# Four-layer graph network on one core: deeper adjacency ring, more first-layer blocks computed during the load, leaky rectifier moved to ScalarE

## The edit

The ring of adjacency pieces has six slots where it had four; the two new ones lie in the part of `feat` that holds the projected rows of the last two chunks, so that the next to last chunk of columns uses five slots, and the last four. 31 blocks are computed in the load where 26 were, 33 behind it where 38 were. The sums of row chunks 2, 3 and 4 are each saved once (before: 0 twice, 3 once), and one saved part is moved to another place once the load is done. Behind the sums, the leaky rectifier runs on ScalarE (Prelu) where VectorE had it, and the staging of groups 4 and 5 of layer 1 stands before the last square root, not behind it. VectorE changes several diagonal blocks with one instruction where it used one for each.

```diff
-    NQ = 4
+    NQ = 6
-    SLOT = [6, 0, 2, 6, 4, 0, 2, 6]
+    SLOT = [0, 2, 6, 0, 2, 4, 6, 2]
...
-        piece = words(work, 0, NQ * PANELS * CH).rearrange("p (q j n) -> p q j n", q=NQ, j=PANELS)
+        piece = [words(t, lo, PANELS * CH).rearrange("p (j n) -> p j n", j=PANELS)
+                 for t, lo in ((work, 0), (work, 1024), (work, 2048), (work, 3072),
+                               (feat, (NC - 1) * TPC * F), (feat, (NC - 2) * TPC * F))]
+        part4, part_moved = (words(work, lo, TPC * F).rearrange("p (t f) -> p t f", t=TPC) for lo in (0, 1024))
...
-                         3: [(2, 0), (2, 1), (0, 2), (1, 2)],
-                         4: [(2, 2), (0, 3), (1, 3)],
-                         5: [(2, 3), (3, 0), (3, 1), (3, 2), (3, 3)],
-                         6: [(3, 4), (1, 4), (2, 4), (0, 4), (1, 5)],
-                         7: [(0, 5), (2, 5), (4, 0), (4, 1), (4, 2)]}
-        AFTER_LOAD = [(4, 3), (4, 4), (4, 5), (4, 6), (1, 6), (2, 6), (0, 6), (0, 7), (1, 7), (2, 7), (3, 5), (3, 6), (3, 7),
-                      (4, 7)] + [(i, j) for i in (5, 6, 7) for j in range(NC)]
+                         3: [(2, 0), (2, 1), (2, 2), (0, 2), (1, 2)],
+                         4: [(3, 0), (3, 1), (3, 2), (3, 3), (0, 3), (1, 3)],
+                         5: [(4, 0), (4, 1), (4, 2), (4, 3), (4, 4), (0, 4)],
+                         6: [(5, 0), (5, 1), (5, 2), (1, 4), (0, 5), (1, 5)],
+                         7: [(5, 3), (5, 4), (0, 6), (1, 6)]}
+        AFTER_LOAD = [(5, 5), (5, 6), (0, 7), (1, 7), (5, 7)] + [(2, j) for j in range(3, NC)] \
+            + [(3, j) for j in range(4, NC)] + [(4, j) for j in range(5, NC)] + [(i, j) for i in (6, 7) for j in range(NC)]
...
+        LAST = (NC - 1) * GROUPS
+        def piece_slot(n):
+            if n < LAST - GROUPS:
+                return n % NQ
+            return (1, 2, 3, 4, 5)[(n - LAST + GROUPS) % 5] if n < LAST else (2, 3, 4, 1)[(n - LAST) % 4]
...
-                    n = c * GROUPS + g - NQ
+                    n = piece_before(c * GROUPS + g)
                     sp.wait_ge(cast_act if by_act(n) else cast_dve, casts_of(n))
                     load_piece(c, g)
...
-                    if c == 5 and g == 0:
-                        act.wait_ge(blk_used, PART0_SUMMED)
-                        copy(part0, ...).then_inc(half_saved, 1)
-                    if c == 6 and g == 4:
-                        act.wait_ge(blk_used, PART3_SUMMED)
-                        copy(part3[:, :, :], ...).then_inc(half_saved, 1)
+                    if (c, g) in ((4, 1), (5, 1), (6, 1)):
+                        part, summed_at = {4: (part3, PART2_SUMMED), 5: (part0, PART3_SUMMED), 6: (part4, PART4_SUMMED)}[c]
+                        act.wait_ge(blk_used, summed_at)
...
+                        copy(part[:, :, :], ps[:, 4:6, :].rearrange("p b (t f) -> p (b t) f", t=2)).then_inc(half_saved, 1)
+            def leaky(c):
+                for t in range(TPC):
+                    act.wait_ge(linear_ready, c * TPC + t + 1)
+                    nc.scalar.activation(hs32[:, t % 2, :], hs32[:, t % 2, :], ACT.Prelu, alpha=SLOPE)\
+                      .then_inc(out_used[0], 1)
...
-                    for c, m in enumerate((24, 32, 40, 48, 56, 64, 71)):
+                    act.wait_ge(half_saved, 2)
+                    copy(part_moved, part0).then_inc(part3_moved, 1)
+                    for c, m in enumerate((10, 18, 25, 33, 40, 47, 55)):
                         stage_rest(done, m)
+                        leaky(c)
+                        stage_rest(m, m + 3)
                         post_std(c)
...
                 if l in (0, 2):
                     stage_groups(0, 0, 4, l + 1)
+                if l == 0:
+                    leaky(NC - 1)
+                    stage_groups(0, 4, 6, 1)
...
                 post_std(NC - 1)
-                if l in (0, 2):
+                if l == 2:
                     stage_groups(0, 4, 6, l + 1)
...
-            def on_diagonal(j, op):
+            def on_diagonal(j, n, op):       # n blocks at once, as pairs of 8-bit values
...
-                        if c == 7 and g == 4:
-                            dve.wait_ge(half_saved, 1)
-                            dve.wait_ge(blk_used, PART0_AGAIN)
-                            nc.vector.tensor_tensor(part0, ps[:, 4:6, :]..., part0, ALU.add).then_inc(part0_added, 1)
...
+                    def linear(t):
+                        if t == 0:
+                            dve.wait_ge(rest_used, rest_sums(c))
+                        if t == 1:
+                            wait(dve, post_done, c)
+                        o_t = sum_slot(c, t)
+                        if c in (2, 3, 4):
+                            part = {2: part3, 3: part_moved, 4: part4}[c]
+                            ch.link(nc.vector.tensor_tensor(y_tmp, o_t, part[:, t, :], ALU.add))
+                            o_t = y_tmp
+                        nc.vector.scalar_tensor_tensor(hs32[:, t % 2, :], o_t, dsc0[:, i0 + t:i0 + t + 1], bias_row,
+                                                       ALU.mult, ALU.add).then_inc(linear_ready, 1)
...
-                        if l == 0:
-                            ch.link(nc.vector.scalar_tensor_tensor(y_t, y_t, 0.01, y_t, ALU.mult, ALU.max))
...
-            EARLY_BANK = {0: 4, 1: 0, 2: 2, 3: 4, 4: 4}
-            opening = [(0, 0), (1, 0), (2, 0), (3, 0), (0, 4 * TPC), (4, 0)]
+            EARLY_BANK = {0: 0, 1: 2, 2: 4, 3: 4, 4: 4, 5: 4}
+            opening = [(i, 0) for i in range(6)]
...
-                if pair == (3, 0):
-                    pe.wait_ge(half_saved, 1)
+                if pair in opening[3:]:
+                    pe.wait_ge(half_saved, pair[0] - 2)
...
-                    pe.wait_ge(out_used[0], {3: 1, 5: 2, 6: 3, 7: 4}[i] * TPC)
+                    pe.wait_ge(out_used[0], {3: 1, 4: 2, 6: 3, 7: 5}[i] * TPC)
```

More of the change, by code:

```diff
@@ L46, in gnn_stack @@
     ALPHA = 0.2
+    SLOPE = 0.01
     EPS = 1e-5
@@ L130, in gnn_stack @@
         ident32 = sb("ident32", [P, P], f32)
+        ident8 = sb("ident8", [P, P], u8)
         part3 = sb("part3", [P, TPC, F], f32)
@@ L184, in gnn_stack @@
         rest_staged, rest_used = sem("rest_staged"), sem("rest_used")
-        part0_added = sem("part0_added")
+        part3_moved = sem("part3_moved")
+        linear_ready = sem("linear_ready")
         diag_done = sem("diag_done")
@@ L264, in gnn_stack @@
         REST = len(rest)
-        assert EARLY_PAIRS + REST == NC * GROUPS and REST % STAGES == 0
+        assert EARLY_PAIRS + REST == NC * GROUPS
         def pairs_after(c, i, j):
             return first_pair[c] + pairs[c].index((i, j * TPC + PANELS)) + 1
-        PART0_SUMMED, PART3_SUMMED, PART0_AGAIN = pairs_after(4, 0, 3), pairs_after(6, 3, 4), pairs_after(7, 0, 5)
+        PART2_SUMMED, PART3_SUMMED, PART4_SUMMED = pairs_after(3, 2, 2), pairs_after(4, 3, 3), pairs_after(5, 4, 4)
         def rest_sums(c):
@@ L301, in by_act, with piece_turn, piece_before @@
         def by_act(g):
-            return g % NQ != NQ - 1
+            return g % 4 != 3
         def casts_of(n):
-            return n // NQ * (NQ - 1) + n % NQ + 1 if by_act(n) else n // NQ + 1
+            return n // 4 * 3 + n % 4 + 1 if by_act(n) else n // 4 + 1
+        LAST = (NC - 1) * GROUPS
[3 more added lines that the diff above has]
+            return (1, 2, 3, 4, 5)[(n - LAST + GROUPS) % 5] if n < LAST else (2, 3, 4, 1)[(n - LAST) % 4]
+        def piece_turn(n):
+            return sum(piece_slot(m) == piece_slot(n) for m in range(n + 1))
+        def piece_before(n):
+            return max(m for m in range(n) if piece_slot(m) == piece_slot(n))
         @block.sync
@@ L312, in load_piece @@
             def load_piece(c, g):
-                sp.dma_start(piece[:, g % NQ, :, :], adj_t.rearrange("(g j p) (c n) -> g c p j n", p=P, j=PANELS, n=CH)
-                             [g, c, :, :, :]).then_inc(piece_in[g % NQ], 16)
+                q = piece_slot(c * GROUPS + g)
+                sp.dma_start(piece[q], adj_t.rearrange("(g j p) (c n) -> g c p j n", p=P, j=PANELS, n=CH)
+                             [g, c, :, :, :]).then_inc(piece_in[q], 16)
             def load_x(src, c, s):
@@ L580, in _ @@
                     if by_act(g):
-                        act.wait_ge(piece_in[g % NQ], (n // NQ + 1) * 16)
-                        copy(adj8[:, g * PANELS:(g + 1) * PANELS, c * CH:(c + 1) * CH], piece[:, g % NQ, :, :])\
+                        act.wait_ge(piece_in[piece_slot(n)], piece_turn(n) * 16)
+                        copy(adj8[:, g * PANELS:(g + 1) * PANELS, c * CH:(c + 1) * CH], piece[piece_slot(n)])\
                             .then_inc(cast_act, 1)
@@ L597, in _ @@
                         copy(wa_sb[:, :, :], ps[:, 3, 0:2 * FB].rearrange("p (k s) -> p k s", s=2)).then_inc(wa_ready, 1)
-                    if c == 5 and g == 0:
-                        act.wait_ge(blk_used, PART0_SUMMED)
```

(101 more changed lines are left out.)

## What the kernel has to compute

```python
# x (4096, 256), adj (4096, 4096) of zeros and ones
def L0(x, adj, weightr, weightd, bias):
    A = adj + eye(N); dinv = rsqrt(A.sum(axis=1))
    A = A * dinv[:, None] * dinv[None, :]
    h = concatenate([x[:2048] @ weightr, x[2048:] @ weightd])
    return leaky_relu(A @ h + bias, negative_slope=0.01)
def L1(x, adj, W1, W2):            # twice: relu(concat([h, adj @ h]) @ W)
    ...
def L2(x, adj, W, b):              # relu((dinv A dinv) @ x @ W.T + b)
    ...
def L3(inp, adj, W, a, wtrans):    # graph attention, two masked softmaxes
    ...
for L in (L0, L1, L2, L3):
    h = maximum(layernorm(x), 0)
    x = x + L(h, adj, ...)
```

## Baseline

| | |
|---|---|
| median of 3 runs | 2209.4 us (2203.1 to 2209.79) |
| the profiled execution's own time | 2211.25 us |
| its span | 2209.5 us |
| granted TensorE clock, mean | 0.987 |
| TensorE busy over the span | 2090.6 us (95%) |
| VectorE busy | 1439.9 us (65%) |
| ScalarE busy | 1459.1 us (66%) |
| DMA, mean rate over the span | 130 GB/s |

### Its profile

The page is one execution under the profiler, slowest core; times in us unless marked ns, Lnnn a source line. Parts: engine busy times, 40 slices in busy tenths (PEclk is TensorE's granted clock), DMA queues, the critical chain, the costliest instruction groups (busy, mean ns, idle before and its releaser), DMA issues.

```text
span 2209.5 us, 27131 instructions
## 1 busy us (share of the span) xinstructions
PE 2090.6 (95%) x10692; PEld 1515.9 (69%) x10692; DVE 1439.9 (65%) x2351; ACT 1459.1 (66%) x1764; POOL 2.1 (0%) x12
## 2 busy tenths in 40 slices
PE   2678999999999999999999999999999999999998
PEld 2456788555554555555555478888888888888886
DVE  5677478200004423325445899999999999999774
ACT  5556666554647555456565578788787969697963
POOL 0000000000000000000000000000000000000000
PEclk9889999999999999999999999999999999999999
DMA  8899424310122122231117564445352626261300
GB/s 300 292 298 301 149 81 138 107 39 20 39 75 69 39 77 71 83 112 48 39 58 230 199 221 143 173 148 173 133 191 97 227 96 217 90 226 58 114 20 10
DMA packets 189727, 287.25 MB, mean 130 GB/s; under 512 B 43168, under 2 KB 115616, under 8 KB 181280
## 3 DMA queue, kind: packets, MB, share of 16 engines
q1 hardware_dynamic: 181152, 277.13, 38.4%
q10 hardware_dynamic: 8448, 8.39, 1.2%
HBM read 243.53 MB, written 33.57 MB: 125 GB/s over the span
## 4 chain that ended last, share of the span: by engine, by line
PE 85%; DVE 6%; DMA 4%; ACT 3%; issue 1%; SPq 0%; POOL 0%; DVEq 0%; ACTq 0%
PE ps L1631 39%; PE ps L1535 30%; PE ps L1552 6%; DMA work<-in_adj_t 4%; PE ps L1408 3%; PE ps L1594 3%; PE ps L1504 1%; ACT big L536 1%; PE ps L1474 1%; PE ps L1461 1%; DVE stat L1160 1%; DVE work L1159 1%; DVE work L1155 1%; DVE work L1149 1%; ACT work L551 0%
## 5 line engine op out<-in xcount | busy, mean ns | idle before, releaser
L536 ACT ACTIVATE work<-big 128x1024 bf16<-128x1024 uint8 x460 | 481.5, 1054 | 328.7 <-PE ps L1535 306.3
L1535 PE MATMUL ps<-work,feat 128*128 128x512 bf16 x3072 | 668.7, 380 | 7.0 <-DVE feat L1097 4.3
L1535 PEld LDWEIGHTS ps<-work,feat 128*128 128x128 f16 x3072 | 300.8, 98 | 368.7 <-issue 6.8
L1631 PE MATMUL ps<-big,work 128*128 128x257 f32 x2048 | 450.9, 381 | 4.0 <-ACT work L834 4.0
L1631 PE MATMUL ps<-big 128*128 128x257 f32 x2048 | 449.3, 380 | 0.2 <-ACT big L834 0.2
L1631 PEld LDWEIGHTS ps<-big,work 128*128 128x128 f32 x2048 | 388.4, 190 | 59.9 <-issue 4.8
L1631 PEld LDWEIGHTS ps<-big 128*128 128x128 f32 x2048 | 388.4, 190 | 55.9 <-ACT big L834 0.7
L1408 PE MATMUL ps<-feat,work 128*128 128x256 f16 x2048 | 241.6, 279 | 14.8 <-DVE work L1031 8.0
L1408 PEld LDWEIGHTS ps<-feat,work 128*128 128x128 bf16 x2048 | 202.9, 100 | 52.2 <-DVE work L1031 13.0
L834 ACT ACTIVATE work<-work 128x2048 f32<-128x2048 f32 x64 | 122.2, 1909 | 79.2 <-DVE work L1335 79.2
L826 ACT ACTIVATE big<-feat,uv_sb 128x512 f32<-128x512 f32 x256 | 163.1, 710 | 15.5 <-PE ps L1631 15.5
(11 more groups left out here) (157 smaller groups left out, 1455.9 us busy)
## 6 DMA issues: line engine op xcount, KB each, us to landing
work<-in_adj_t SPq DMA_DIRECT2D x128, 512.0 KB, 4.9
big<-in_adj_t SPq DMA_DIRECT2D x64, 1024.0 KB, 5.2
feat<-in_adj SPq DMA_DIRECT2D x56, 1024.0 KB, 7.2
h_spill<-work SPq DMA_DIRECT2D x32, 512.0 KB, 4.3
feat<-h_spill SPq DMA_DIRECT2D x32, 512.0 KB, 5.0
x_spill<-work SPq DMA_DIRECT2D x24, 512.0 KB, 3.0
work<-in_x SPq DMA_DIRECT2D x16, 512.0 KB, 5.3
work<-x_spill SPq DMA_DIRECT2D x16, 512.0 KB, 4.4
```

The costliest lines, as they stand in the source:

```text
L536: return nc.scalar.activation(out_, in_, ACT.Copy, **kw)
L1535: ins = mm(ps[:, bank + f, :], parts[:, j, h, f * P:(f + 1) * P], stage[:, g % STAGES, jj, :], start=(fresh and h == 0), stop=(end and h = ...
L1631: ins = mm(ps[:, 4 * s + t, 0:YW], quads[k % RING][:, jj, t * P:(t + 1) * P], Yb[:, j, s, :], start=(j == 0), stop=(j == NT - 1), skip_gro ...
```

## Timing with the edit

Change in run time: -1.3%.

| | before | after |
|---|---|---|
| median | 2207.3 us (4 runs, 2203.1 to 2209.79) | 2179.95 us (4 runs, 2173.56 to 2180.07) |
| ratio, 95% interval | | 0.9867 (0.9851 to 0.9883) |
| span of the profiled execution | 2209.5 us | 2178.0 us |
| its mean granted TensorE clock | 0.987 | 0.993 |

The medians lie 27.3 us apart (their quotient, 0.9876, is inside the interval), the two profiled spans 31.5 us: the profiled execution of the kernel before took 2211.25 us, 4 us over its median.

The account below looks back on a forecast made before the run. The prediction took the stream of pieces to bound the load and TensorE the stage behind it. Its terms, 17.5 us (moved blocks), 2.75 (seam) and 5 (ring), made 25 us: 2184 us, 8 times in 10 between 2171 and 2198.

Parts of the forecast that it names:

- The deeper ring: In the load: raising two earlier stretches to the third's 314 GB/s would gain 9 us; 5 us counted.
- Most of it should hide in the load: The moved products need 17.5 us in the load at full clock; TensorE's 42.6 idle us of 180 should hide most.
- Behind the load: In the TensorE-bound second stage: moving out five blocks, ten pairs of 1.75 us, takes 17.5 us off the path.
- The last gap at the seam to layer 1: Staging groups 4 and 5 before the last square root removes TensorE's 2.75 us wait on ScalarE.
- Rectifier and diagonal: Behind the load: this work leaves VectorE, off the path there; ScalarE's extra work fits beside staging; nothing counted.
- The two other terms: Ten pairs moved out of the second stage, 17.5 us, and the wait removed at layer 1's seam, 2.75 us.
- The forecast's danger: Added blocks overfill the load's chunks, casts are held back, the load grows over 20 us: 2215 us; slower, chance 0.05.
- The clock: In the load: six blocks of 3.5 us beside projections at a lowered clock could leave TensorE behind.

## Looking back

### Why the time was right and its parts were not

**The outcome.** The kernel became 1.3% faster (ratio 0.9867, 0.9851 to 0.9883), 2179.95 us where 2184 was forecast, inside the range of 2171 to 2198. The main cause is the ring of six slots: put alone into the kernel before, it gave 2184.66 us (ratio 0.9889, 0.9873 to 0.9906) and shortened the load by 26.4 us, from 246.6 to 220.2 us. The added blocks, rectifier and reordering together brought 4.7 us more by the medians (the two intervals overlap) and 6.4 us by the profiled spans, 2184.4 to 2178.0. Of the 6.4, about 4.5 lie before layer 1's first matmul, where the blocks act. The other 2 lie in layer 1's first row block: 0.7 is the reordering of the staging, and the rest goes with a lowered clock in the profiled execution with the ring alone, granted 0.64 and 0.50 from 373 to 377 us behind a 2.75 us wait of TensorE, where the kernel before kept 1.00 behind the same wait. That rest is put down to no edit.

**The deeper ring: the term that was sized wrong.** The forecast took the kernel before's fastest stretch, 314 GB/s, as what the stream could do, which made 9 us, and cut it to 5 us for the added work in the same chunks. The stream could do more: with six slots 352 GB/s from 60 to 120 us, and 362 with the ring alone. 314 was not a ceiling but the rate of four slots in a stretch where TensorE held the others up less. In the kernel before ScalarE waits in turn for pieces (42.2 us of 180) and for TensorE's transposes (20.6 us), in the order of its program, and a new piece can start only when its slot has been cast: the queue that issues the pieces waited 76.1 us of the 120 from 60 to 180 us for ScalarE's casts, and 61.4 with the ring alone. One place shows how a wait reaches the stream: ScalarE waited 2.36 us for a transpose until 74.2 us, and from 77 to 78 us the stream moved 53 GB/s. That six slots gain by carrying the stream over such waits is the likely reading; no run separates it from the plain effect of more pieces under way at once, which is there in the first 60 us too (333 against 300 GB/s), where TensorE does little. ScalarE's wait for pieces fell from 42.2 to 21.4 us in the kernel with the ring alone. The Trainium skill, Perfetto Trace Analysis, section Optimization Strategy, says that a gap which keeps coming back on the engine that should be saturated can mean too few buffers. This case agrees: the DMA share from 60 to 120 us went from 0.87 to 1.01 by two slots.

**"Most of it should hide in the load": not with six slots.** The forecast counted TensorE's idle time in the load, 42.6 us of 180, as room for 17.5 us of products, though it held back 4 us of the ring's gain for them. Moving the blocks cost the load 11.0 us with six slots (220.2 to 231.2 us) and 7.4 us with four (246.6 to 254.0), so 6.5 and 10.1 of the 17.5 us were hidden. Idle time in a stretch is not room when it is spread over chains of short waits, and when another part of the change shortens the stretch: at the faster pace TensorE had no idle time left ahead of the degree sums (the tiny matmuls that end each chunk) of three middle chunks. The chunk that got three more blocks took 32.3 us instead of 26.8. With 24 of the early pairs multiplied with one half of the rows only, and their staging and the saved sums kept, that chunk took 25.8 us and the load ended at 221.7 us: TensorE's time was most of what was paid, 8.5 of the 11.8 us in the four chunks that got blocks. The other 3.3 us, nearly all in the two chunks behind it, stay unexplained. So of the 15.4 us that the blocks save behind the load (143.8 us with the ring alone, 128.4 with the change), about 4.5 are left with six slots, against a scatter of 1.8 us between two executions with the same program in the load.

**Behind the load: right.** 17.5 us were forecast for ten pairs of 1.75 us, 15.2 were measured. The missing 2 us are waits: TensorE waited 4.6 us for ScalarE's staging there; before, it waited 2.7 us, 1.7 for VectorE and 1.0 for ScalarE. The last gap at the seam to layer 1 was not removed but split: 2.75 us of waiting became 0.81 and 1.25, which is 0.7 us gained where 2.75 were counted.

**Rectifier and diagonal: nothing, as counted.** With the rectifier put back on VectorE the kernel took 2176.34 us (ratio 0.9857, 0.9841 to 0.9873), not to be told from the change. What VectorE no longer computes it partly waits for: its period for the first row chunk was 12.9 us with the rectifier on VectorE and 14.0 us with it on ScalarE, for the next three 15.3 us and 14.3 to 14.9. The Trainium skill, Perfetto Trace Analysis, section Optimizing Scalar/DVE Operations, says that such a move may make sense when VectorE is saturated; in the kernel before it was busy for 79 of the 120 us from 240 to 360 us, and the runs show no gain. The diagonal work was not tried by itself.

**Why the sum came out: in part luck.** For the load the forecast had a net 5 us, 9 from the ring less 4 for the added work; measured were 26.4 gained and 11.0 lost, 15.4 net. The two other terms were forecast at 20.3 us and measured at 15.8. So the load was 10.4 us too small and the rest 4.5 us too large, and 4 us of the traces' 31.5 are the slow profiled execution of the kernel before; by the medians 27.3 us were gained where 25 were forecast. The forecast's danger, added blocks that overfill the chunks, was right in direction only: with four slots they lengthened the load by 7.4 us and not by over 20, and the whole rest of the change still gave 2203.34 us, ratio 0.9980 (0.9969 to 0.9991), not 2215.

**The clock.** The forecast had the granted clock of 0.83 and 0.86 as a danger for the added work. It rose with the ring alone to 0.95 and 0.97 and with the whole change to 0.93 and 0.99: of the two levels 1.2 and 2.4 GHz the upper one most of the time. With four slots and the added blocks it was 0.86 and 0.94 and the load was longer than before, so more TensorE work by itself did not pay through the clock. How much of the 26.4 us came by the clock that rose along with the ring, and not by the pieces alone, stays open.

### What to carry to other kernels

A rate measured under a shallow ring is that ring's rate, not the stream's; where one engine waits by turns for the stream and for another engine, deepen the ring before judging either. Count idle time as room only at the pace that the stage will have after the whole change, chunk by chunk: here five blocks of 3.5 us, moved to where TensorE had been idle for a quarter of the time, cost 2.2 us of load each. A total that comes true does not show that its parts did: run each part alone.

### What the runs showed of the hardware

One core's stream of 512 KB pieces moved 344 to 362 GB/s from 60 to 120 us in the four kernels with six slots in turn, at a DMA share of 0.97 to 1.01, and 294 and 301 GB/s in the two with four. In the first 60 us, where TensorE does little, it was 333 with the ring alone against 300 GB/s. A piece took a median of 4.8 us from issue to landing with four slots and 6.4 to 6.6 with the ring alone (60 to 180 us); by an estimate from these times and the rates of 290 and 342 GB/s, 2.7 of four and 4.2 of six slots were under way on average, and the others held pieces being cast or waiting for it. A higher granted clock came along with a better fed stage, without one more matmul in the program: 0.83 to 0.95 from 60 to 120 us with the ring alone.
